# Issuing the first two experts' weights two turns later in a decoder layer

**Trace summary.** How to read it: one execution, slowest core, us unless ns; L and a number is a source line. 1 busy time by engine, 2 the same in 40 slices (tenths; PEclk the granted TensorE clock), 3 DMA queues, 4 the chain that set the end, 5 groups by cost and what they waited for, 6 DMA issues and landing times. The chain is left out here.

```text
span 629.4 us, 19889 instructions
## 1 busy us (share of the span) xinstructions
PE 567.8 (90%) x5744; PEld 511.7 (81%) x5744; DVE 480.9 (76%) x2105; ACT 376.1 (60%) x993; POOL 330.8 (53%) x562
## 2 busy tenths in 40 slices
PE   4489999999999999999999799827999999999990
PEld 4478888888888878878888587617999999999990
DVE  2268889989999999999999578633877687777771
ACT  0147777777777777777787477624544535545430
POOL 2135455665675766666666456540244545536445
PEclk9679999999999999999999699857999999999995
DMA  7666755756555555565556562113586886877810
GB/s 201 164 197 183 214 147 156 210 137 179 156 139 174 160 154 162 163 170 151 159 166 219 187 211 71 36 39 123 154 263 215 263 263 214 272 222 246 275 34 21
DMA packets 90391, 108.02 MB, mean 172 GB/s; under 512 B 14110, under 2 KB 78419, under 8 KB 90350
## 3 DMA queue, kind: packets, MB, share of 16 engines
q1 hardware_dynamic: 83664, 100.35, 54.1%
q0 software_dynamic: 4096, 5.81, 2.9%
q10 hardware_dynamic: 2590, 1.36, 0.9%
HBM read 81.97 MB, written 26.32 MB: 172 GB/s over the span
## 5 line engine op out<-in xcount | busy, mean ns | idle before, releaser
L1406 POOL TENSOR_TENSOR space<-space,mx 100x400 f32<-100x400 f32 x128 | 108.0, 854 | 93.4 <-DVE mx L1128 92.9
L1128 DVE CUSTOM_DVE_ANT_0 space<-bank,cst 100x100 f32<-100x100 f32 x512 | 102.4, 255 | 12.3 <-PE bank L576 9.6
L804 PE MATMUL bank<-bxT,w 128*128 128x200 f32 x512 | 91.7, 338 | 2.1 <-ACT bxT L837 2.1
L804 PEld LDWEIGHTS bank<-bxT,w 128*128 128x128 f32 x512 | 88.4, 194 | 2.6 <-ACT bxT L837 2.6
L879 ACT ACTIVATE space<-space 100x400 f32<-100x400 f32 x128 | 66.6, 534 | 14.2 <-POOL space L1406 14.1
L826 PE MATMUL bank<-w2h,hh 128*100 128x256 f32 x256 | 72.9, 285 | 0.1
L826 PE MATMUL bank<-w2h,hl 128*100 128x256 f32 x256 | 71.9, 281 | 0.0
L826 PE MATMUL bank<-w2l,hh 128*100 128x256 f32 x256 | 71.8, 280 | 0.0
L588 PE MATMUL bank<-cst,space 100*100 100x100 f32 x512 | 66.9, 254 | 1.0 <-ACT space L879 1.0
L837 ACT ACTIVATE pT<-bank 100x400 f32<-100x400 f32 x128 | 63.5, 497 | 1.3 <-PE bank L602 0.9
L1038 ACT ACTIVATE space<-bank,b 128x200 f32<-128x200 f32 x64 | 23.7, 422 | 57.6 <-PE bank L804 57.6
(11 more groups left out here) (136 smaller groups left out, 1525.9 us busy)
## 6 DMA issues: line engine op xcount, KB each, us to landing
w<-in_w SPq DMA_DIRECT2D x32, 1024.0 KB, 6.0
cT<-in_ctxT SPq DMA_DIRECT2D x32, 361.0 KB, 4.2
keys_d<-khl SPq DMA_DIRECT2D x64, 100.0 KB, 3.1
queries_d<-qhl SPq DMA_DIRECT2D x64, 100.0 KB
kM<-keys_d SPq DMA_DIRECT2D x64, 100.0 KB, 2.4
qS<-queries_d SPq DMA_DIRECT2D x32, 200.0 KB, 3.1
slots<-empty SPq DMA_DIRECT2D x5, 650.0 KB, 4.0
space<-slots SPq DMA_DIRECT2D x16, 203.1 KB
```

The lines of the kernel that those rows point to most:

```text
L804: i = mm(psH[q][:, (j % 2) * CAP:(j % 2 + 1) * CAP], w1[:, r, c, j * P:(j + 1) * P], bxT[:, r, c, :], start=c == 0, stop=c == DC - 1)
L1128: i = dve.tensor_tensor_reduce(sc[:, h, :], psS[g % 2][0:S, j * S:(j + 1) * S], dec, 1.0, -3.0e38, ALU.mult, ALU.max, mx[:, h:h + 1])
L1406: pool.tensor_tensor(quad, quad, mx[:, g * HQ:(g + 1) * HQ].rearrange("p (h o) -> p h o", o=1).broadcast_to([S, HQ, S]), ALU.subtract).the ...
```

**Timings so far.**

| What | us |
|---|---|
| Time, median of three runs (624.66, 629.14, 624.84) | 624.84 |
| The profiled execution's own time | 631.23 |
| Its span | 629.4 |
| TensorE busy (90%) | 567.8 |
| VectorE busy (76%) | 480.9 |
| ScalarE busy (60%) | 376.1 |
| GpSimd busy (53%) | 330.8 |
| First matmul of expert 0 starts at | 427.6 |

**Computes.**

```python
x = _layernorm(x + attn(x))                    # 16 heads, keys and values through a latent of 64
x = _layernorm(x + xattn(x, ctx, ctx, mask))   # ctx: 32 x 361 x 256
# experts: E = 16, D = 256, H = 1024, cap = 200 rows each
score = softmax(xf @ Wg + bg); gate = max(score); idx = argmax(score)
buf = zeros(E, cap, D).at[idx, pos].add(xf)
h = relu(einsum('ecd,edh->ech', buf, W1) + b1)
y = einsum('ech,ehd->ecd', h, W2) + b2
x = _layernorm(x + y[idx, pos] * gate)
```

**Change tried.** The block that issues the weights and biases of experts 0 and 1 leaves turns 16 and 17 and goes to turns 18 and 19. It also moves down within the turn, behind the first `load_cT`. The last context load of the kernel is issued in turn 18, at that `load_cT`, directly ahead of the block's new place. Nothing is computed otherwise.

```diff
-                if isinstance(u, int) and u in (B // 2, B // 2 + 1):
-                    r = u - B // 2
-                    load_w1(r, r)
-                    load_b1(r, r)
-                    load_w2(r, r)
-                    load_b2(r, r)
                 store(b(-11))
                 if not isinstance(u, int) or u >= 2:
                     write_queries(p(-1))
                 if not isinstance(u, int) or 2 * u + (-4) >= 2:
                     load_xN(b(-4))
                 if not isinstance(u, int) or 2 * u + (-5) >= 2:
                     load_cT(b(-5))
+                if isinstance(u, int) and u in (B // 2 + 2, B // 2 + 3):
+                    r = u - B // 2 - 2
+                    load_w1(r, r)
+                    load_b1(r, r)
+                    load_w2(r, r)
+                    load_b2(r, r)
                 store(b(-10))
```

**Estimate beforehand.** TensorE and VectorE together bound the kernel up to the loop's last turns. A 4.0 us wait plus 4.2 to 6.3 us of half clock summed to 8 to 10 us; about 8 was taken: 617 us, range 612 to 623.

**After the run.** Change in run time: -0.52%.

The changed kernel takes 623.2 us in the median of 14 runs (621.86 to 625.5); the kernel before takes 626.57 us in the median of 14 runs (623.39 to 629.14). The ratio is 0.9948, with a 95% interval of 0.993 to 0.9966: 3.4 us faster. The forecast was 617 us, between 612 and 623, so the direction was right, the time lies just outside the range, and the gain is less than half of the one forecast. The forecast also counts from 624.84 us, the median of the first three runs; from 626.57 the same gain of about 8 us would end at 618.6.

The account below looks back on a forecast made before the run.

Parts of the forecast that it names:

- The stall: Turn 16: two 1,024 KB transfers ahead of the context load make TensorE wait 4.0 us; moving them removes the wait.
- The half clock: Behind that wait the granted clock is 0.50 for 12.6 us; without the pause it stays 1.00, saving 4.2 to 6.3 us.
- The new place: Moved loads behind the last context load, DMA share 0.14, over 25 us before first use: new cost under 1 us.
- the way to a slower kernel: Loop's end: 4 MB ahead of output stores and routed-row writes causes a wait, about 628 us; over 1% slower: 0.05.

**Why the forecast had the side right and the size wrong.**

**The measured outcome.** The gain of 3.4 us is what is left of two opposite effects: without the weights ahead of it turn 16 no longer stalls, and in turn 19 expert 1's weights hold up something else. Take first turns 16 to 18, from the last input load of turn 15 to the last context load of turn 18. They took 43.1 to 43.8 us in three of five traced executions of the kernel before (mean 43.4; 46.2 and 46.5 in the other two), and 37.6 in the changed one: 5.8 us less than in those three. From there to the first load of expert rows, the end of the loop, the changed kernel took 42.1 us, and the same three executions took 39.6 to 40.7 (mean 40.3): 1.8 us more. 5.8 less 1.8 is 4.0 us, where the three (mean 627.1 us) and the traced changed kernel (623.2) are 3.9 us apart and the timed medians 3.4. Over all five executions it is 7.0 less 2.0; the two long ones stand 3.1 and 4.7 us above the median of 626.57. The timed runs agree: with expert 1's weights behind the loop, and all else as in the changed kernel, the kernel took 620.94 us, a ratio of 0.9912 where the change as made has 0.9948. So 5.5 us are to be had, and about 2.3 of them are lost to the new place.

**The stall (right).** The prediction said that 2,048 KB ahead of a context load hold TensorE up for 4.0 us. With expert 0's weights alone left in turn 16 the wait of 4.1 us was there and the gain was gone (ratio 1.001). In the first traced execution the two context loads of turn 16 took 7.7 and 7.9 us to land; in the changed kernel, 3.6 and 4.2. Its work on the context tile began 10.6 us behind the beginning of turn 16, where the three executions took 14.8 to 15.5: 4.5 of the 5.8 us, close to the 4.0 forecast. The Trainium skill, "DMA: Bandwidth & Descriptors", section "Queues, rings and completion order", says that on each DMA engine descriptors of one queue are consumed in ring order; this case's traces agree: with the weights issued just behind the first context load instead of ahead of it, the wait for the tile was gone, and the DMA share was as high. But order is not all: in that run turns 16 to 18 still took 41.5 us and not 37.6. The weights held up the writes of routed rows there as well (6.5 to 7.3 us to land and not 2.7 to 4.5), and ScalarE waited 5.7 us for them and not 0.6. The prediction, which priced only the context tile and the clock, did not see that; how much of the 3.9 us these waits make is not shown.

**The half clock (mechanism right, size wrong).** This step failed. The prediction took 4.2 to 6.3 us for a half clock of 12.6 us behind the wait. Six extra matmuls in the wait kept the clock at 1.00, and the four matmuls on the late context tile then took 1.38 us, where they took 2.77 us behind the unfilled wait; so it is TensorE's idle time that brings the clock down. But the profiled execution was one of the long ones: behind the wait the half clock lasted about 12.6 us in two of five executions and about 5 us in the other three, one of them (627.3 us) near the median. From the beginning of the work on the late context tile to the last context load of turn 18 it took 31.8 and 32.0 us in the two, 28.3 in each of the three, and 27.5 in the one traced execution with the wait filled. So the half clock cost about 4.3 us in the long executions and 0.7 to 0.8 in the others; with a wait of 4.0 to 4.4 us the sum for a typical execution was about 5 us, and not 8 to 10. The term was sized from one execution that was 4.7 us above the median. The prediction saw that the profiled one was slower and took off only a little. What sets the length of the half clock was not found. In the timed medians the extra matmuls gained nothing (627.48 us, ratio 1.001, 0.9981 to 1.0039), which fits a typical cost under 1 us but cannot resolve it. The Trainium skill, "TensorE: Matmul & The Clock Gate", section "Part 1: The HAM clock gate", calls the low clock the default state, which activity releases; the stretches agree, with 0.50 behind a pause and 1.00 where the pause was filled.

**The new place (wrong).** This step failed too. The prediction put the cost of the moved loads at under 1 us, since the DMA engines were busy only 0.14 of that stretch and the weights were due 25 us later. Both hold (the first expert's matmuls on weights begin at 420.1 us), and they are about the weights, not about their neighbours. One write of routed rows, issued 2.4 us behind the first of expert 1's weights, took 7.0 us to land; without these weights the write at the same place took 2.7. ScalarE had to wait 3.3 us for it before it could reuse the row buffer, and TensorE waited 3.5 us for the copy behind it in ScalarE's order. With expert 1's weights behind the loop TensorE's wait was gone and the end of the loop took 39.6 us and not 42.1. The prediction named this path, but only as the way to a slower kernel. It came in part: one such wait, at the price of some 40% of what was to be had (2.3 of 5.5 us). A DMA share averaged over 20 us could not show it. What counts is who waits for a small transfer while a large one is in flight.

**Not the cause.** The load of expert 0's weights in turn 18 has a collision too (ScalarE waits 1.2 us for another row write), but with it left in place, and expert 1's weights behind the loop, the end of the loop took 39.6 us, as little as in any execution of the kernel before. And the expert loop did not change: from the first load of expert rows to the end of the span it takes 206.0 us, and 205.5 to 206.4 before.

**What to carry to other kernels.**

A large prefetch belongs behind every small load that something waits for soon, and away from small writes whose buffer is reused at once. To price the new place, look for the waits on transfers of every queue there, not at the mean DMA share. And a term that hangs on the clock's recovery should be sized from several executions: here it was about 4.3 us in two and 0.8 us in three, behind the same wait.

**What the runs showed of the hardware.**

A wait of 4.0 to 4.4 us was followed by a half clock that lasted about 5 us from the wait's end in three executions and about 12.6 us in two, with TensorE busy throughout from the end of the wait. The executions of the kernels that load 2,048 KB in turn 16 spread widely: 8.4 us in 31 runs of the kernel before (621.5 to 629.9 us) and 5.2 to 8.7 us in the smaller groups of 10 to 17 runs. Those of the changed kernel spread by 3.6 us (14 runs), and with expert 1's weights behind the loop by 2.7 us (10 runs). A transfer issued by GpSimd on its own queue is not shielded from SyncE's: behind expert 1's 2,048 KB a row write took 7.0 us and not 2.7, and in turn 16 the row writes took 5.8 to 7.3 us wherever expert 0's weights were loaded there, and 4.1 to 4.8 us where they were not. The Trainium skill, "DMA: Bandwidth & Descriptors", section "Queues, rings and completion order", has each DMA engine take turns between its queues packet by packet; the write of 7.0 us landed at 399.2 us, within a microsecond of the weights issued ahead of it (8.6 us to land, at about 398.4 and 399.4 us), so if the engines took turns, that did not bring it through early; no run here shows the turns themselves.
